# Storing a chunk of running maxima in seven parts, with new shares of picked columns, in a graph-network kernel

## The chip, the cores and the metric

One Trainium2 chip, one core. The metric is the device time of one execution in microseconds (us); the times before are the median of three runs.

## The reference, cut to what matters

Two rounds of message passing with maximum as the aggregate, over 12500 nodes of 96 features and 400000 edges that are sorted by destination, all in float32:

```python
def _egnn_conv(x, src, dst, edge_attr, W_msg, W_edge, W_root, b):
    msg = x[src] @ W_msg + edge_attr @ W_edge            # 400000 x 96
    agg = jax.ops.segment_max(msg, dst, num_segments=x.shape[0])
    agg = jnp.where(jnp.isneginf(agg), 0.0, agg)
    return agg + x @ W_root + b

h = jnp.maximum(_layernorm(x, axis=-1), 0.0)
c1 = leaky_relu(_egnn_conv(h, src, dst, edge_attr_32, W1_msg, W1_edge, W1_root, b1))
c2 = leaky_relu(_egnn_conv(c1, src, dst, edge_attr_32, W2_msg, W2_edge, W2_root, b2))
return x + c2
```

## The kernel before, in words

**Stages.** A norm stage over the nodes writes the table of messages x @ W_msg to DRAM; edge pass one goes over all edges; a middle node stage closes round one and writes the second table; edge pass two; a last node stage writes the output. Only the edge passes are touched.

**An edge pass.** Each of the 128 partitions holds 3125 consecutive edges, in CHUNKS = 125 chunks of T = 25 columns; a column is one edge on each partition, 128 x 96 values. Tiles of a chunk are in rings of RING = 3. For each column the pass needs the source node's message row, adds the attributes' product, and keeps a running maximum along the partition.

**Two ways to the source's message.** Columns below tg are gathered: GpSimd issues one indirect DMA for a column from the table into rows (L454). The columns from tg on are picked: an engine reads the node's address from the tile picks on one partition into registers (L282, `engine.load`), and copies one column of feat_t, 96 partitions x 1, for each of the 128 edges (L290) into pick_t, and TensorE multiplies it by W_msg (L616). POOL_COLUMNS lists the values of tg that the chunks cycle through, for pass one and two. Of the (25 - tg) x 128 picks of a chunk VectorE makes the first DVE_ROWS (144 in pass one, 208 in pass two), in batches of 8, and ScalarE the rest, in batches of 16 (the first two of 8). The last BARE = 2 chunks of a pass are gathered whole.

**VectorE** goes through the columns in order (L1039): one instruction for each takes the maximum of the running value plus a penalty and the bank of TensorE, and counts the semaphore columns. Behind a column it makes one batch of picks of the next chunk (slots_of spreads them; where there are more batches than columns, some columns have two), with the register load of the batch after it issued ahead. In pass one it also builds one-hot matrices for a histogram (L992, L996), at columns 0, 4 and 8, and adds the histogram (L1031) at the chunk's start.

**ScalarE** makes its picks of chunk k, then copies the turned attributes of chunk k + 1 out of PSUM (L767 to L770).

**TensorE** works in groups of 4 columns (QUADS, seven groups, the last of one column), in four banks: the attributes' product (L606), gathered rows added by an identity (L609), picked columns (L616). A group waits until VectorE has freed its bank.

**SyncE** issues the rest in a fixed order, for each chunk k from 3 on: ids and picks of chunk k (L339, L346; they wait for the gathers and picks of chunk k - 3), the attributes of chunk k (L352, 3200 bytes a partition; waits until chunk k - 3's are turned), the store of chunk k - 3 (L362; waits for all its 25 columns; 9600 bytes a partition), the penalties of chunk k (L357). The last chunk is stored in two parts, 20 columns and 5. A store is waited for by VectorE three chunks later, before it writes the same part of the ring, and by GpSimd at the seam (mend_seams), which follows the pass.

Of the kernel before, what the change touches and what calls it, by code (L numbers as in the profile page):

```python
# [37 lines left out]
N, D = 12500, 96  # L38
E, DE = 400000, 32
# [21 lines left out]
T = 25  # L61
RING = 3
CHUNKS = EPP // T
LAST = CHUNKS - 1
BARE = 2
POOL_COLUMNS = [[22], [22, 21]]
DVE_ROWS = [144, 208]
PICKS = 4
FROM = T - PICKS
SCRATCH = 8192  # L70
LOADED, ACT_LOADED = 8, 16
QUADS = [(4 * g, min(4, T - 4 * g)) for g in range((T + 3) // 4)]
NQ = len(QUADS)
TAIL = T - 5
HOT_PARTS = [(0, 9), (9, 17), (17, 25)]
BANK_OF = [0, 1, 2, 3, 0, 1, 2]

# [6 lines left out]
def wait_slot(engine, semaphore, count):  # L84


    if not isinstance(count, int) or count > 0:
        engine.wait_ge(semaphore, count)  # L88
# [28 lines left out]
assert P * EPP == E and CHUNKS * T == EPP and len(BANK_OF) == NQ and T % 4 == 1  # L117
assert P % ACT_LOADED == 0 and all(n % ACT_LOADED == 0 for n in DVE_ROWS)


def build(nc, x, src, dst, edge_attr, w_msg, w_edge, w_root, bias, out):
    with ExitStack() as ctx:  # L122
        def sb(name, shape, dt=F32):
            return ctx.enter_context(nc.sbuf_tensor(name, shape, dt))
# [7 lines left out]
        def sems(name, n):  # L132
            return [sem(f"{name}{i}") for i in range(n)]
# [6 lines left out]
        def by_group(a):  # L140
            return a.rearrange("(p q j) f -> p q (j f)", p=NP, q=NG)

        def by_chunk(a):
            return a.rearrange("(p k t) f -> p k (t f)", p=P, t=T)
# [4 lines left out]
        attr_chunks = by_chunk(edge_attr)  # L149
        run_chunks = by_chunk(run_rows[0:E, :])  # L150
# [20 lines left out]
        run = sb("run", [P, RING, T * D])  # L171
        attr = sb("attr", [P, RING, T * DE])
# [74 lines left out]
        class EdgePhase:  # L247

            def __init__(s, name, layer):
                shares = POOL_COLUMNS[layer]  # L250
                s.tg = [shares[k % len(shares)] for k in range(CHUNKS - BARE)] + [T] * BARE
                s.dve_from = [(tg - FROM) * P for tg in s.tg]
                s.act_from = [first + DVE_ROWS[layer] for first in s.dve_from]
                s.attr_loaded, s.ids_loaded = sems(name + "_attr_loaded", RING), sems(name + "_ids_loaded", RING)
# [62 lines left out]
        @block.sync  # L317
        def _(sp):
            x_groups = by_group(x)

            def load_x(to, it, b):


                for part in (slice(0, WIDE), slice(WIDE, NP)):
                    sp.dma_start(to[part, :], x_groups[part, NR * it + b, :]).then_inc(x_loaded[b], 16)


            def norm_loads(it):
                for b in range(NR):

                    wait_slot(sp, norm.ready, NR * (it - 1) + b + 1)
                    wait_slot(sp, pool_normed, NR * (it - 1) + b + 1)
                    load_x(x_in[:, b, :], it, b)

            def ids_loads(ph, k):

                c = k % RING
                wait_slot(sp, ph.gathered[c], gathers(ph, k - RING) if k >= RING else 0)
                sp.dma_start(ids[:, c, :], src_chunks[:, k, :]).then_inc(ph.ids_loaded[c], 16)  # L339
                if ph.tg[k] == T:  # L340
                    return

                wait_slot(sp, ph.picked_by_act, k - RING + 1)
                wait_slot(sp, ph.picked_by_dve, k - RING + 1)
                with nc.allow_non_contiguous_dma(reason="the addresses of a column onto one partition"):
                    sp.dma_start(picks[:, c, :].rearrange("o (t p) -> o t p", t=PICKS),  # L346
                                 pick_table[:, PICKS * k:PICKS * (k + 1)].rearrange("p t -> t p")).then_inc(ph.picks_loaded[c], 16)

            def attr_loads(ph, k):

                wait_slot(sp, ph.turned, 2 * (k - RING + 1))
                sp.dma_start(attr[:, k % RING, :], attr_chunks[:, k, :]).then_inc(ph.attr_loaded[k % RING], 16)  # L352

            def pen_loads(ph, k):

                wait_slot(sp, ph.columns, T * (k - RING + 1))
                sp.dma_start(pen[:, k % RING, :], penalty[:, T * k:T * (k + 1)]).then_inc(ph.pen_loaded[k % RING], 16)  # L357

            def edge_store(ph, k, first=0, last=T):
                c = k % RING  # L360
                sp.wait_ge(ph.columns, T * k + last)
                sp.dma_start(run_chunks[:, k, first * D:last * D], run[:, c, first * D:last * D]  # L362
                             ).then_inc(ph.stored[c], 16)

            def edge_pass(ph):
                for k in range(RING):
                    attr_loads(ph, k)
                if ph is edges[0]:
                    sp.wait_ge(consts_made, 1)
                for k in range(RING):  # L370
                    pen_loads(ph, k)
                for k in range(RING, CHUNKS):
                    ids_loads(ph, k)
                    attr_loads(ph, k)
                    edge_store(ph, k - RING)
                    pen_loads(ph, k)
                for k in range(CHUNKS - RING, LAST):
                    edge_store(ph, k)

                edge_store(ph, LAST, 0, TAIL)  # L380
                edge_store(ph, LAST, TAIL, T)

            def x_loads():
                def loads(it):
                    for b in range(NR):

                        wait_slot(sp, fin.stored[b], 16 * it)
                        load_x(msg_out[:, b, :], it, b)

                loads(0)  # L390
                with sp.Fori(1, NSTEPS) as it:
                    loads(it)

            norm_loads(0)
            with sp.Fori(1, NSTEPS) as it:
                norm_loads(it)
            sp.wait_ge(addresses_made, 1)
            sp.dma_start(pick_table, pick_addresses[:, :]).then_inc(table_stored, 16)
            sp.wait_ge(table_stored, 16)
            for k in range(RING):  # L400
                ids_loads(edges[0], k)
            edge_pass(edges[0])
            for k in range(RING):
                ids_loads(edges[1], k)
            edge_pass(edges[1])
            for b in range(NR):
                sp.wait_ge(mid.stored[b], 16 * NSTEPS)
            x_loads()
            for b in range(NR):
                sp.wait_ge(fin.stored[b], 16 * NSTEPS)  # L410
# [3 lines left out]
        def _(pool):  # L414
# [44 lines left out]
            def mend_seams(ph):  # L459

                for c in range(RING):
                    pool.wait_ge(ph.stored[c], 16 * (len(range(c, CHUNKS, RING)) + (c == LAST % RING)))
                pool.wait_ge(zero_stored, 32)
                pool.indirect_dma_start(out=seam_rows[:, :], out_offset=None, in_=run_rows,
                                        in_offset=bass.IndirectOffsetOnAxis(ap=seam_ids[:, 0:1], axis=0),
                                        ).then_inc(ph.seam_gathered, 16)
                pool.wait_ge(ph.seam_maxed, 1)
                pool.indirect_dma_start(out=run_rows,
                                        out_offset=bass.IndirectOffsetOnAxis(ap=seam_ids[:, 0:1], axis=0),
                                        in_=seam_max[:, :], in_offset=None).then_inc(ph.seam_stored, 16)  # L470
                pool.wait_ge(ph.seam_stored, 16)
# [28 lines left out]
        def _(pe):  # L500
# [74 lines left out]
            def edge_pass(ph, layer):  # L575
                def turn_attr(k):

                    c = k % RING
                    pe.wait_ge(ph.attr_loaded[c], 16 * (k // RING + 1))
                    wait_slot(pe, ph.copied, 3 * k)  # L580
                    for g, (t, n) in enumerate(QUADS):
                        into = turn_a if g < 4 else turn_b
                        tr = pe.transpose(into[0:n * DE, (g % 4) * P:(g % 4 + 1) * P],  # L583
                                          attr[:, c, t * DE:(t + n) * DE], ident[:, :])
                        if g in (3, NQ - 1):
                            tr.then_inc(ph.turned, 1)

                turn_attr(0)
                for k in range(CHUNKS):
                    c, tg = k % RING, ph.tg[k]  # L590
# [212 lines left out]
        def _(dve):  # L803
# [178 lines left out]
            def edge_pass(ph, layer):  # L982
# [35 lines left out]
                def step(k):  # L1018
                    c, nxt = k % RING, (k + 1) % RING
                    parts = picks_of(k + 1) if k < LAST else []  # L1020
                    dve.wait_ge(ph.pen_loaded[c], 16 * (k // RING + 1))

                    wait_slot(dve, ph.stored[c], 16 * (k // RING))
                    if parts:
                        dve.wait_ge(ph.picks_loaded[nxt], 16 * ((k + 1) // RING + 1))
                    ready = [addresses(dve, nxt, *part) for part in parts[:1]]
                    for t in range(T):
                        g, s = t // 4, t % 4
# [86 lines left out]
```

## Time and profile before

| | us |
|---|---|
| median of 3 runs (lowest, highest) | 7220.33 (7219.34, 7220.56) |
| profiled execution | 7216.9 |
| its span | 7215.2 |
| GpSimd busy in the span | 5386.0 (75%) |
| ScalarE busy | 6060.2 (84%) |
| VectorE busy | 5533.9 (77%) |
| TensorE matmuls busy | 4286.0 (59%) |

GpSimd's busy time is the time of its DMA instructions; about 0.30 us between two of them is "issue", its own time. Register loads are not counted as busy: where an engine is held up by one, it shows as idle time put down to "issue". In the rows PE is TensorE, DVE VectorE, ACT ScalarE, POOL GpSimd, SP SyncE.

### The profile page before, as it was taken

Reading aid. Unit: us, or ns where it says so; the run is one execution under the profiler, and the core shown is the slowest. Engines: PE = TensorE matmul, PEld = TensorE weight load, DVE = VectorE, ACT = ScalarE, POOL = GpSimd, SP = SyncE. Lnnn points to the kernel's source line nnn. Section 1 sums busy time; section 2 is a strip of 40 time slices with the busy share of each in tenths; the row PEclk is TensorE's granted clock in tenths of the full one; section 3 lists DMA queues with packets and bytes.
Section 4 is the critical chain, followed back from the end, with each engine's and each line's share of the span. In section 5 each row is a group of like instructions: output and inputs, shape, how many; then the busy total and the mean of one; then the engine's idle time right before and its main releaser. Section 6 shows DMA issues by size and latency. Waiting matters only on the chain. (4 is left out here: it accounts for less than half of the span.)

```text
span 7215.2 us, 159841 instructions
## 1 busy us (share of the span) xinstructions
PE 4286.0 (59%) x13988; PEld 2786.3 (39%) x13988; DVE 5533.9 (77%) x50892; ACT 6060.2 (84%) x59868; POOL 5386.0 (75%) x5705
## 2 busy tenths in 40 slices
PE   5666656666656665665665555556565555555554
PEld 4444444444444443444453333333333333333333
DVE  6888888888888888888547777777777777777773
ACT  5989998888888888888259899889889999998970
POOL 5777777777777777777677777777777777777776
PEclk9666666666666666666656666666666666666665
DMA  3343333333333433333333333333333343333333
GB/s 112 99 106 103 103 98 106 96 106 101 101 103 98 105 97 105 100 102 104 88 75 98 106 104 98 105 106 99 103 105 103 99 106 104 98 105 106 98 108 101
DMA packets 469372, 732.86 MB, mean 102 GB/s; under 512 B 300624, under 2 KB 313508, under 8 KB 436244
## 3 DMA queue, kind: packets, MB, share of 16 engines
q0 software_dynamic: 180960, 278.32, 18.6%
q1 hardware_dynamic: 277528, 426.43, 18.4%
q10 hardware_dynamic: 9756, 17.95, 0.8%
q14 instruction: 1016, 8.32, 0.4%
q8 instruction: 112, 1.84, 0.1%
HBM read 397.01 MB, written 322.05 MB: 100 GB/s over the span
## 5 line engine op out<-in xcount | busy, mean ns | idle before, releaser
L454 POOL DMA_INDIRECT rows<-msg_table,ids x5451 | 5155.4, 946 | 1689.9 <-issue 1671.0
L290 ACT COPY pick_t<-feat_t 96x1 f32 x58976 | 5774.8, 187 | 663.7 <-issue 618.7
L290 DVE COPY pick_t<-feat_t 96x1 f32 x43296 | 3125.9, 141 | 1039.7 <-issue 666.6
L606 PE MATMUL bank<-w_blocks,attr_t 128*128 128x384 f32 (+1 forms) x3500 | 1933.0, 645 | 2739.9 <-DVE run L1039 2021.4
L606 PEld LDWEIGHTS bank<-w_blocks,attr_t 128*128 128x128 f32 (+1 forms) x3500 | 797.4, 258 | 3558.0 <-DVE run L1039 1997.8
L1039 DVE SCALAR_TENSOR_TENSOR run<-run,pen,bank 128x96 f32<-128x96 f32 x6250 | 1893.7, 303 | 307.5 <-PE bank L609 231.6
L609 PE MATMUL bank<-rows,ident 128*128 128x384 f32 (+1 forms) x3008 | 1482.4, 583 | 0.0
L609 PEld LDWEIGHTS bank<-rows,ident 128*128 128x128 f32 x3008 | 756.4, 252 | 618.4 <-issue 396.1
L992 DVE TENSOR_TENSOR hot<-iota_bank,node_p 128x1125 bf16<-128x1125 f32 x375 | 462.5, 1233 | 0.4
L616 PE MATMUL bank<-w_msg,pick_t 96*128 96x96 f32 x1598 | 419.8, 398 | 0.0
L996 DVE TENSOR_TENSOR hot<-iota_bank,node_j 128x900 bf16<-128x900 f32 x375 | 379.9, 1013 | 0.0
L616 PEld LDWEIGHTS bank<-w_msg,pick_t 96*128 96x128 f32 x1598 | 361.2, 292 | 41.9 <-issue 41.7
L571 PEld LDWEIGHTS spare_bank<-hot 128*125 128x125 bf16 x3125 | 345.8, 221 | 10.5 <-DVE hot L996 2.8
L571 PE MATMUL spare_bank<-hot 128*125 128x100 bf16 x3125 | 338.4, 297 | 2.3 <-DVE hot L996 2.3
L583 PE MATMUL turn_a<-ident,attr 128*128 128x128 f32 x1000 | 264.5, 420 | 2.5 <-ACT attr_t L770 1.4
L481 POOL DMA_INDIRECT node_in<-run_rows,end_ids x200 | 196.5, 982 | 68.1 <-issue 55.8
L767 ACT COPY attr_t<-turn_a 128x512 f32<-128x512 f32 x250 | 143.7, 575 | 94.6 <-PE turn_a L583 94.6
L583 PEld LDWEIGHTS turn_a<-ident,attr 128*128 128x128 f32 x1000 | 216.1, 242 | 3.9 <-issue 2.3
L583 PE MATMUL turn_b<-ident,attr 128*128 128x128 f32 x750 | 211.2, 420 | 0.0
L891 DVE TENSOR_TENSOR node_in<-node_in,bank 125x480 f32<-125x480 f32 x40 | 26.2, 654 | 202.5 <-DMA node_in<-run_rows,end_ids 202.5
L537 PE MATMUL bank<-w_root,feat_t 97*125 97x96 f32 x400 | 100.3, 436 | 80.2 <-DVE node_in L891 80.2
L583 PEld LDWEIGHTS turn_b<-ident,attr 128*128 128x128 f32 x750 | 143.6, 203 | 0.0
(97 smaller groups left out, 831.1 us busy)
## 6 DMA issues: line engine op xcount, KB each, us to landing
run_rows<-run SPq DMA_DIRECT2D x248, 1200.0 KB
attr<-in_edge_attr SPq DMA_DIRECT2D x250, 400.0 KB
rows<-msg_table,ids POOLq DMA_INDIRECT x5451, 2.5
msg_table<-msg_out ACTq DMA_DIRECT2D x40, 234.4 KB
out<-msg_out ACTq DMA_DIRECT2D x20, 234.4 KB
rows<-in_x SPq DMA_DIRECT2D x20, 210.0 KB
msg_out<-in_x SPq DMA_DIRECT2D x20, 210.0 KB
ids<-in_src SPq DMA_DIRECT2D x250, 12.5 KB
```

The lines of the kernel that those rows point to most:

```text
L290: ins = copy(pick_t[:, c, at + n:at + n + 1], feat_bytes[:, bass.ds(address - feat_at, 4)].bitcast(F32))
L454: pool.indirect_dma_start(out=rows[:, c, t * D:(t + 1) * D], out_offset=None, in_=table, in_offset=bass.IndirectOffsetOnAxis(ap=ids[:, c, ...
L481: pool.indirect_dma_start(out=node_in[:, b, j * D:(j + 1) * D], out_offset=None, in_=run_rows, in_offset=bass.IndirectOffsetOnAxis(ap=end_ ...
L571: mm = pe.matmul(spare_bank[0:NP, 0:NODES], hot_p[:, t, :], hot_j[:, t, :], start=(t == 0), stop=(t == T - 1))
L583: tr = pe.transpose(into[0:n * DE, (g % 4) * P:(g % 4 + 1) * P], attr[:, c, t * DE:(t + n) * DE], ident[:, :])
L606: pe.matmul(to, attr_t[0:n * DE, c, g * P:(g + 1) * P], w_blocks[layer][0:n * DE, 0:n * D], start=True, stop=False)
L609: mm = pe.matmul(to[:, 0:rest * D], ident[:, :], rows[:, c, t * D:(t + rest) * D], start=False, stop=(t + n <= tg))
L616: mm = pe.matmul(to[:, (u - t) * D:(u - t + 1) * D], pick_t[:, c, (u - FROM) * P:(u - FROM + 1) * P], w_msgs[layer][:, :], start=False, st ...
L767: act.copy(attr_t[:, c, 0:4 * P], turn_a[:, 0:4 * P]).then_inc(ph.copied, 1)
L992: dve.tensor_tensor(hot_p[:, first:last, :], iota_bank[:, 0:NP].unsqueeze(1).to_broadcast([P, last - first, NP]), node_p[:, bass.ds(T * k ...
L996: ins = dve.tensor_tensor(hot_j[:, first:last, :], iota_bank[:, 0:NODES].unsqueeze(1).to_broadcast([P, last - first, NODES]), node_j[:, ba ...
L1039: dve.scalar_tensor_tensor(out=run[:, c, t * D:(t + 1) * D], in0=was, scalar=pen[:, c, t:t + 1], in1=bank[BANK_OF[g]][:, s * D:(s + 1) * D ...
```

## The change

POOL_COLUMNS becomes five values in pass one and three in pass two, DVE_ROWS grows by 16 in both passes. The store of every chunk goes in seven DMAs, one a quad of columns, each issued when its quad is done (1536 bytes a partition, the last 384). The attributes of the chunk three ahead are loaded in five DMAs of five columns (640 bytes a partition), one issued ahead of each of the first five parts of the store, where one DMA stood ahead of the store. Semaphore counts follow. The special case for the last chunk's store goes.

```diff
-POOL_COLUMNS = [[22], [22, 21]]
-DVE_ROWS = [144, 208]
+POOL_COLUMNS = [[22, 22, 22, 22, 21], [21, 22, 21]]
+DVE_ROWS = [160, 224]
...
-TAIL = T - 5
+ATTR_PARTS = 5
...
-            def attr_loads(ph, k):
+            def attr_loads(ph, k, parts=range(ATTR_PARTS)):
 
                 wait_slot(sp, ph.turned, 2 * (k - RING + 1))
-                sp.dma_start(attr[:, k % RING, :], attr_chunks[:, k, :]).then_inc(ph.attr_loaded[k % RING], 16)
+                for n in parts:
+                    at = slice(n * T // ATTR_PARTS * DE, (n + 1) * T // ATTR_PARTS * DE)
+                    sp.dma_start(attr[:, k % RING, at], attr_chunks[:, k, at]).then_inc(ph.attr_loaded[k % RING], 16)
...
-            def edge_store(ph, k, first=0, last=T):
-                c = k % RING
-                sp.wait_ge(ph.columns, T * k + last)
-                sp.dma_start(run_chunks[:, k, first * D:last * D], run[:, c, first * D:last * D]
-                             ).then_inc(ph.stored[c], 16)
+            def edge_store(ph, k):
+
+                for g, (t, n) in enumerate(QUADS):
+                    if k + RING < CHUNKS and g < ATTR_PARTS:
+                        attr_loads(ph, k + RING, [g])
+                    sp.wait_ge(ph.columns, T * k + t + n)
+                    sp.dma_start(run_chunks[:, k, t * D:(t + n) * D], run[:, k % RING, t * D:(t + n) * D]
+                                 ).then_inc(ph.stored[k % RING], 16)
...
                 for k in range(RING, CHUNKS):
                     ids_loads(ph, k)
-                    attr_loads(ph, k)
                     edge_store(ph, k - RING)
                     pen_loads(ph, k)
-                for k in range(CHUNKS - RING, LAST):
+                for k in range(CHUNKS - RING, CHUNKS):
                     edge_store(ph, k)
-
-                edge_store(ph, LAST, 0, TAIL)
-                edge_store(ph, LAST, TAIL, T)
...
-                    pool.wait_ge(ph.stored[c], 16 * (len(range(c, CHUNKS, RING)) + (c == LAST % RING)))
+                    pool.wait_ge(ph.stored[c], 16 * NQ * len(range(c, CHUNKS, RING)))
...
-                    pe.wait_ge(ph.attr_loaded[c], 16 * (k // RING + 1))
+                    pe.wait_ge(ph.attr_loaded[c], 16 * ATTR_PARTS * (k // RING + 1))
...
-                    wait_slot(dve, ph.stored[c], 16 * (k // RING))
+                    wait_slot(dve, ph.stored[c], 16 * NQ * (k // RING))
```

## Rows read from the trace of the kernel before

**Rows 1.** Windows: stretch, length, busy (instructions) of PE, PEld, DVE, ACT, POOL, clock, DMA.
```profile
86.40:3537.60 3451.20, 2100.61 (x7985) 1448.31 (x7985) 2863.86 (x21738) 2997.43 (x29895) 2611.57 (x2756) 0.68 0.38 101
3698.10:7061.40 3363.30, 1940.76 (x4967) 1109.02 (x4967) 2545.94 (x28652) 2983.78 (x29820) 2541.98 (x2694) 0.66 0.39 102
```

**Rows 2.** Groups by line, gathers, 200 to 3500 us, then 3750 to 6970 us.
```profile
L454 POOL DMA_INDIRECT rows<-msg_table,ids x2644 | 2494.9, 944 | 805.8 <-issue 804.0 <-PE bank L609 1.5 <-PE bank L616 0.3
...
L454 POOL DMA_INDIRECT rows<-msg_table,ids x2580 | 2434.4, 944 | 786.3 <-issue 782.6 <-PE bank L609 3.7
```

**Rows 3.** Groups by line, ScalarE's picks, 200 to 3500, 3750 to 6970, 300 to 1000 us.
```profile
L290 ACT COPY pick_t<-feat_t 96x1 f32 x28800 | 2820.1, 187 | 336.3 <-issue 314.8
...
L290 ACT COPY pick_t<-feat_t 96x1 f32 x28623 | 2803.0, 187 | 316.0 <-issue 293.7
...
L290 ACT COPY pick_t<-feat_t 96x1 f32 x6257 | 612.4, 187 | 66.7 <-issue 61.9
```

**Rows 4.** Groups by line, VectorE: two from 200 to 3500, one 3750 to 6970, one 215 to 425 us.
```profile
L1039 DVE SCALAR_TENSOR_TENSOR run<-run,pen,bank 128x96 f32<-128x96 f32 x3034 | 923.6, 304 | 211.2 <-PE bank L609 159.9 <-issue 7.1 <-DVE run L1039 0.5
...
L1031 DVE TENSOR_TENSOR hist<-hist,spare_bank 125x100 f32<-125x100 f32 x122 | 31.5, 259 | 56.6 <-issue 56.6
...
L1039 DVE SCALAR_TENSOR_TENSOR run<-run,pen,bank 128x96 f32<-128x96 f32 x2987 | 899.5, 301 | 25.0 <-PE bank L609 6.3 <-issue 5.0
...
L1039 DVE SCALAR_TENSOR_TENSOR run<-run,pen,bank 128x96 f32<-128x96 f32 x202 | 61.4, 304 | 3.1 <-PE bank L609 0.5
```

**Rows 5.** Loads of picks, 3750 to 6970 us, ns min/median/max; SyncE's longest wait, whole span.
```profile
L282 DVEq TENSOR_LOAD <-picks x3108: 591/593/2008, 3749.5 to 6969.4; - x195
L282 ACTq TENSOR_LOAD <-picks x1909: 543/1019/3342, 3749.6 to 6969.9; - x191
...
SPq L362 <- DVE run L1039: 5206.3, 250, 31.0
```

**Rows 6.** Windows, columns as in rows 1, the stretch of one store in pass two.
```profile
5022.30:5025.80 3.50, 3.50 (x6) 1.75 (x6) 0.79 (x12) 1.53 (x16) 2.59 (x4) 0.50 0.99 369
```

**Rows 7.** Timeline: start, length, engine, line; SyncE, VectorE, ScalarE around that store.
```profile
5021.47 0.33 SPq L362 DMA_DIRECT2D run_rows<-run  x1
...
5022.06 0.31 DVE L1039 SCALAR_TENSOR_TENSOR run<-run,pen,bank 128x96 f32<-128x96 f32 x1
5023.47 0.57 DVE L290 COPY pick_t<-feat_t 96x1 f32 x8 [1.09 <-issue]
5025.66 0.27 DVE L290 COPY pick_t<-feat_t 96x1 f32 x3 [1.62 <-issue]
...
5026.42 0.30 DVE L1039 SCALAR_TENSOR_TENSOR run<-run,pen,bank 128x96 f32<-128x96 f32 x1
...
5025.95 4.22 ACT L290 COPY pick_t<-feat_t 96x1 f32 x42 [2.12 <-issue]
```

**Rows 8.** Waits of VectorE, 7024 to 7066.2 us: us in total, times, longest.
```profile
DVE run L1039 <- PE bank L609: 24.4, 6, 12.1
```

**Rows 9.** Windows, columns as in rows 1, store of five columns at pass two's end.
```profile
7066.90:7067.30 0.40, 0.32 (x2) 0.32 (x3) 0.03 (x1) 0.00 (x0) 0.00 (x0) 1.00 0.81 312
7067.30:7067.70 0.40, 0.40 (x3) 0.40 (x4) 0.00 (x0) 0.00 (x0) 0.00 (x0) 1.00 1.04 303
```

**Rows 10.** Timeline of VectorE at pass two's start, and bare columns near its end.
```profile
3730.14 0.31 DVE L1039 SCALAR_TENSOR_TENSOR run<-run,pen,bank 128x96 f32<-128x96 f32 x1 [14.74 <-PE bank L609]
3730.97 0.57 DVE L290 COPY pick_t<-feat_t 96x1 f32 x8 [0.51 <-issue]
3731.84 0.57 DVE L290 COPY pick_t<-feat_t 96x1 f32 x8 [0.31 <-issue]
3732.34 0.30 DVE L1039 SCALAR_TENSOR_TENSOR run<-run,pen,bank 128x96 f32<-128x96 f32 x1
...
3733.26 0.30 DVE L1039 SCALAR_TENSOR_TENSOR run<-run,pen,bank 128x96 f32<-128x96 f32 x1
...
7014.70 9.10 DVE L1039 SCALAR_TENSOR_TENSOR run<-run,pen,bank 128x96 f32<-128x96 f32 x25
```

## The prediction

> **What bounds the kernel now.** The stretches come first [rows 1]: the two edge passes, 86.4 to 3537.6 us and 3698.1 to 7061.4 us, are 6814.5 of the span's 7215.2 us. The work in them goes chunk by chunk, 125 chunks of 25 columns a pass, and GpSimd issues one gather for each column that isn't picked. Inside either pass GpSimd waits for nothing but its own issue: 2644 gathers take 2494.9 us and 805.8 us ahead of them, 3300.7 / 2644 = 1.248 us each, and pass two gives (2434.4 + 786.3) / 2580 = 1.248 us [rows 2]. Nobody holds a gather up, so GpSimd sets the pace: 22 x 1.248 = 27.46 us a chunk in pass one, 21.5 x 1.248 = 26.84 us in pass two.
>
> The reader should see next how close the two engines behind it are, those that pick columns. ScalarE copies 28800 picks in the 3300 us of the first window and 28623 in the 3220 us of the second; at 240 a chunk that is 27.5 and 27.0 us a chunk. In pass one it starts late and catches up: 6257 in the 700 us from 300 us on, 26.85 us a chunk, are its need there [rows 3]. VectorE finishes 2987 columns in 3220 us of pass two, 26.95 us a chunk, and waits for TensorE only 6.3 us: it is full too. In pass one it waits 159.9 us for TensorE, 1.3 us a chunk, and where it still catches up, 202 columns in 210 us are 26.0 us a chunk [rows 4]. Pass two is a three-way tie. GpSimd decides it because the last two chunks have 25 gathers and no picks each: VectorE, which was late by then, waits 24.4 us for TensorE between them [rows 8].
>
> **Where both full engines lose time.** A pick's address comes by a register load from the tile picks. In pass two these take 0.593 us on VectorE (8 registers) and 1.019 us on ScalarE (16) in the median, but up to 2.008 and 3.342 us [rows 5]. The chunk at 5022 us shows where the long ones are. SyncE issues the store of a chunk at 5021.47; from 5022.3 to 5025.8 the DMA engines are full, share 0.99, 369 GB/s [rows 6]. In that stretch VectorE idles 1.09 + 1.62 us ahead of its pick copies and ScalarE 2.12 us. VectorE's first two columns of the chunk start 4.36 us apart, 5022.06 and 5026.42 [rows 7]; at the start of the pass, with no store ahead, the same pair is 2.20 us apart, 3730.14 and 3732.34 [rows 10]. So I take 2.0 us a chunk as what the store costs VectorE in pass two, and 1.9 us for ScalarE in both passes, a little under the 2.12 us of this chunk. In pass one VectorE is at the histogram and the one-hots when the store runs; its idle time ahead of the histogram, 56.6 us over 120 chunks [rows 4], bounds it at 0.47 us, and I take 0.3.
>
> **The change, part by part.**
> 1. Fewer gathers. Pass one: 123 x 22 + 50 = 2756 become 24 x 109 + 66 + 50 = 2732. Pass two: 2695 become 41 x 64 + 50 = 2674. That is 24 x 1.248 = 30.0 us and 21 x 1.248 = 26.2 us off GpSimd, 56.2 in all; its pace becomes 27.21 and 26.63 us a chunk. TensorE gets 0.2 of a pick column more a chunk; VectorE's 6.3 us of waiting for it in pass two [rows 4] show it ahead, and cover that.
> 2. VectorE takes two more batches of eight a chunk. With no column between them batches come 0.87 us apart, 3730.97 to 3731.84; with a column, 0.92 us, 3732.34 to 3733.26 [rows 10]. In pass two every column has a batch already, so two are extra: 2 x 0.87 = + 1.75 us. In pass one 18 batches become 20, in columns that had none; a bare column is some 0.36 us (9.10 us for 25) [rows 10]: 2 x (0.92 - 0.36) = + 1.1 us.
> 3. ScalarE's 240 picks a chunk become 249.6 and 245.3, at 612.4 / 6257 = 0.098 us each [rows 3]: + 0.9 and + 0.5 us.
> 4. The store in seven. The long hold goes: - 2.0 us for VectorE in pass two, - 0.3 in pass one, - 1.9 for ScalarE. Each part brings a short one; call their sum over a chunk h on VectorE and s on ScalarE. No row shows a part of four columns beside register loads. The low bound is nothing, if every part falls between loads; below nothing is excluded, since the long hold is already taken off whole. The high bound: a store of five columns near the end fills the DMA engines from 7066.9 to about 7067.7 [rows 9], 0.8 us, so four columns 0.65 us; a load inside the long store runs some 3.4 times slower (2.008 for 0.593 [rows 5]), so a part costs at most 0.65 x 0.7 = 0.45 us, six of them 2.7 us a chunk. For VectorE the phase is fixed, as the column itself releases the part: issue 5021.47, DMA engines full at 5022.3, 0.85 us later [rows 6, 7], about one beat of 0.92 us. A load fills 0.59 of that beat, so the packets come near the end of one load and are mostly through when the next has begun. I take h = 0.2 us, near the low end. ScalarE has no such phase and is in a load two thirds of its time (1.02 of 16 x 0.098 us): 6 x 0.45 x 0.66 = 1.8 at most; I take s = 1.2.
> 5. SyncE issues ten more DMAs a chunk, about 0.35 us each [rows 7], some 4 us of 27; it waits 5206.3 us for VectorE in the span [rows 5], which hides them. Behind each wait on columns stand the next parts, then pen, ids and picks of later chunks; these come after the last column, as before. The attributes' last part is issued two thirds through a store and used a chunk later: nothing, unless SyncE fell behind the columns, which it doesn't at two issues in four columns (3.7 us).
> 6. Larger counts on semaphores cost nothing. The last store has one column, not five: about 0.5 us earlier in each pass, - 1 us.
>
> **The sum.** Pass two: VectorE needs 26.95 - 2.0 + 1.75 + 0.2 = 26.9 us a chunk, ScalarE 27.0 - 1.9 + 0.5 + 1.2 = 26.8, GpSimd 26.63. Over 122 chunks VectorE's end moves by 122 x (26.9 - 26.95) = - 6 us, and the 24.4 us that it now waits in the last two chunks lie in front of it: - 30 us, further than GpSimd's - 26.2. So GpSimd's term stands. Pass one: VectorE 26.0 - 0.3 + 1.1 + 0.2 = 27.0, ScalarE 26.85 - 1.9 + 0.9 + 1.2 = 27.05, GpSimd 27.21: GpSimd again. The profiled execution took 7216.9 us (span 7215.2): 7216.9 - 56.2 - 1 = 7160, plus 4 us for the start of pass one, where both others begin a chunk late. The runs' median, 7220.3, is 3.4 us above the profiled one: **7167 us**, - 0.7%.
>
> **Two rules to weigh.** "DMA: Bandwidth & Descriptors" of the Trainium skill, section Bandwidth, advises transfers of 1 MiB or more; this change cuts 1.2 MB into parts of 196 KB. Here the short store ran at 303 to 312 GB/s beside 369 for the long one [rows 6, 9]. By the rule stores would be slower, and the sum the same, since nobody waits for one.
> The page "SBUF — State Buffer" of the Trainium skill, section SBUF: two separate sides, holds that DMA transfers and engine accesses can't contend. The idle times beside the store [rows 7] speak against it for register loads. By the rule there would be no long hold to remove, which is rival 3.
>
> **Rivals.**
> 1. *Each part holds VectorE anew*, the one that ends slower. If the tail of the load in flight must wait until the part is through, each costs about 0.35 us: h = 2.1, 28.8 us a chunk in pass two. Its end moves by 122 x (28.8 - 26.95) - 24.4 = + 201 us, pass one gives 30: 7391. At h = 1.2, 27.9 us: + 92 - 30, 7282. It decides from h = 0.7, where 122 x 0.45 - 24.4 = + 30 eats pass one's gain. For it: the phase that I rely on is a tenth of a microsecond wide. Against it: the part is shorter than a beat.
> 2. *ScalarE becomes the bound.* With s = 1.9, as much as now, it needs 27.75 us in pass one and 27.5 in pass two: with the same room of 24.4 us, 122 x 0.54 - 24.4 = + 41, less 30, and 122 x 0.5 - 24.4 = + 37: 7268. For it: more picks on a full engine. Against it: short holds overlap loads less than a long one, in which a load always waits.
> 3. *The store isn't what holds the loads.* Then 2.0 us stay, 1.75 come: 28.7 us on VectorE, + 189 - 30: 7379. Against it: the match in time [rows 6, 7].
> 4. *In between*: h = 0.5 to 0.8 gives 27.2 to 27.5 us, + 6 to + 43 less 30: 7196 to 7233.
>
> **How the numbers follow.** Forecast, with h up to 0.4 (7190): 0.50. Rival 4: 0.18, rival 1: 0.18, rival 2: 0.09, rival 3: 0.05. No change is 0.2%, 14.4 us, about what a measurement of this kernel can tell apart. Rival 4 puts 0.05 below and 0.11 within it, rival 2's mild side 0.02 each: faster 0.57, same 0.13, slower 0.30. The floor is GpSimd's, 7160 less a few us. The upper end, 7330, is h = 1.6 and leaves out the worst of rivals 1 and 3.
>
> **What would show it.** Right: 5406 gathers at 1.248 us with GpSimd waiting for issue alone; VectorE's longest loads near 1 us; no idle time above 1 us ahead of its copies at a chunk's start; columns in pass two at 26.6 to 26.9 us a chunk. Wrong: columns over 27.2 us a chunk, gathers that wait for TensorE's messages, VectorE without its wait in the last two chunks (rival 1); ScalarE below 245 picks in 27 us while VectorE waits for TensorE (rival 2).

## The result and the profile after

| | before, us | after, us |
|---|---|---|
| median (lowest, highest) | 7220.44 (7219.34, 7220.69) | 7354.53 (7347.35, 7358.36) |
| profiled execution, its span | 7216.9, 7215.2 | 7354.1, 7352.4 |
| pass one, first gather's start to last gather's end | 3452.1 | 3437.5 |
| from there to pass two's first gather | 159.6 | 164.4 |
| pass two, first gather's start to last gather's end | 3364.3 | 3511.9 |
| the rest | 152.8 | 152.2 |

The kernel is slower: ratio 1.0185, 95% interval 1.0167 to 1.0202. The forecast was 0.7% faster. The time that came is in pass two, + 147.6 us; pass one gives back 14.6 us of the 30 that were expected. The stretches, first of the kernel before, then of the changed one, with the columns of [rows 1]; [rows 1] end where the last gather starts, these end 0.9 us later, where it ends:

```profile
86.40:3538.50 3452.10, 2100.61 (x7985) 1448.31 (x7985) 2863.86 (x21738) 2997.43 (x29895) 2612.47 (x2756) 0.68 0.38 101
...
3698.10:7062.40 3364.30, 1940.76 (x4967) 1109.02 (x4967) 2546.57 (x28654) 2983.78 (x29820) 2542.92 (x2695) 0.66 0.39 102
...
86.40:3523.90 3437.50, 2123.24 (x8013) 1449.48 (x8013) 2955.43 (x23679) 3104.90 (x30999) 2590.25 (x2732) 0.70 0.40 101
...
3688.30:7200.20 3511.90, 1900.87 (x5005) 1098.40 (x5006) 2685.39 (x30608) 3073.15 (x30540) 2522.86 (x2674) 0.65 0.39 98
```

The gathers are as few as the change says, 2732 and 2674, but they no longer run through. The groups by line of the changed kernel from 3800 to 6900 us, gathers and VectorE's columns; [rows 2] and [rows 4] answer to them:

```profile
L455 POOL DMA_INDIRECT rows<-msg_table,ids x2358 | 2224.8, 943 | 876.8 <-issue 692.5 <-PE bank L617 183.7 <-PE bank L610 0.6
L1040 DVE SCALAR_TENSOR_TENSOR run<-run,pen,bank 128x96 f32<-128x96 f32 x2734 | 823.3, 301 | 46.6 <-issue 33.5 <-PE bank L610 11.7
```

VectorE finishes 2734 columns in 3100 us, 3100 x 25 / 2734 = 28.35 us a chunk, and GpSimd, which could do 26.63, waits 183.7 us for TensorE's messages, that is for banks and rows that VectorE hasn't worked off. VectorE waits for TensorE 11.7 us only. The wait of 24.4 us in the last two chunks [rows 8] is gone; here is all that VectorE waits for from 7135 to 7206.2 us:

```profile
DVE pick_t L290 <- issue: 5.7, 16, 0.6
DVE run L1040 <- issue: 0.5, 1, 0.5
```

The line of the loads of picks, 3750 to 7120 us, and what one part of a store does to them (timelines of SyncE and VectorE, the load, ns min/median/max):

```profile
L282 DVEq TENSOR_LOAD <-picks x3327: 591/594/1855, 3750.1 to 7119.3; - x196
L282 ACTq TENSOR_LOAD <-picks x1943: 543/1021/2187, 3750.1 to 7118.6; - x195
...
5031.73 0.30 DVE L1040 SCALAR_TENSOR_TENSOR run<-run,pen,bank 128x96 f32<-128x96 f32 x1
...
5032.06 0.33 SPq L367 DMA_DIRECT2D run_rows<-run  x1
...
L282 DVEq TENSOR_LOAD <-picks x1: 836/836/836, 5032.5 to 5032.5; - x1
...
5033.37 0.57 DVE L290 COPY pick_t<-feat_t 96x1 f32 x8 [0.42 <-issue]
5034.24 0.57 DVE L290 COPY pick_t<-feat_t 96x1 f32 x8 [0.30 <-issue]
```

The column ends at 5032.03 and its part is issued at 5032.06. The load that starts at 5032.5 would end at 5033.1; the part's packets come at about 5032.9, and the load takes 0.836 us. The copies behind it start 0.42 us late. The windows show the packets: the DMA share goes from 0.08 to 1.01 within 0.2 us.

```profile
5032.80:5032.90 0.10, 0.10 (x2) 0.06 (x1) 0.10 (x1) 0.10 (x3) 0.10 (x1) 1.00 0.08 31
5032.90:5033.00 0.10, 0.10 (x2) 0.10 (x1) 0.05 (x1) 0.10 (x3) 0.10 (x1) 1.00 0.65 246
5033.00:5033.10 0.10, 0.10 (x3) 0.10 (x2) 0.00 (x0) 0.10 (x3) 0.02 (x1) 1.00 1.01 384
```

The last row of the timeline is a second batch behind the same column, 0.87 us after the first; the new shares add two such batches a chunk.

### The profile page after: what moved, and what is told of

It reads as the page before. It is cut to its first block, busy times and chain, and to the rows that moved or that the text cites. A ratio compares the mean times of both kernels' runs of the same rounds, so it can differ in the third digit from the quotient of the medians.

```text
span 7352.4 us, 168840 instructions
## 1 busy us (share of the span) xinstructions
PE 4276.7 (58%) x14078; PEld 2781.6 (38%) x14078; DVE 5776.0 (79%) x54828; ACT 6256.9 (85%) x61692; POOL 5340.6 (73%) x5660
## 4 chain that ended last, share of the span: by engine, by line
DVE 55%; issue 17%; ACT 16%; DVEq 6%; POOL 2%; PE 1%; ACTq 1%; DMA 1%; POOLq 0%; SPq 0%
DVE pick_t L290 34%; ACT pick_t L290 16%; DVE run L1040 15%; DVEq L282 6%; DVE hot L993 3%; DVE hot L997 3%; POOL node_in L482 2%; ACTq L282 1%; DMA node_in<-run_rows,end_ids 1%; PE bank L527 1%; POOL rows L455 0%; PE bank L607 0%; ACT attr_t L770 0%; PE bank L610 0%; DVE node_in L895 0%
## 5 line engine op out<-in xcount | busy, mean ns | idle before, releaser
L290 ACT COPY pick_t<-feat_t 96x1 f32 x60800 | 5965.0, 187 | 524.8 <-issue 476.6
L290 DVE COPY pick_t<-feat_t 96x1 f32 x47232 | 3409.6, 141 | 1128.0 <-issue 750.8
L610 PE MATMUL bank<-rows,ident 128*128 128x384 f32 (+1 forms) x3008 | 1452.8, 573 | 0.0
L617 PE MATMUL bank<-w_msg,pick_t 96*128 96x96 f32 x1688 | 460.3, 406 | 202.4 <-ACT pick_t L290 202.4
L617 PEld LDWEIGHTS bank<-w_msg,pick_t 96*128 96x128 f32 x1688 | 384.6, 294 | 256.9 <-ACT pick_t L290 214.8
```

The costliest lines, as they stand in the source:

```text
L290: ins = copy(pick_t[:, c, at + n:at + n + 1], feat_bytes[:, bass.ds(address - feat_at, 4)].bitcast(F32))
L610: mm = pe.matmul(to[:, 0:rest * D], ident[:, :], rows[:, c, t * D:(t + rest) * D], start=False, stop=(t + n <= tg))
L617: mm = pe.matmul(to[:, (u - t) * D:(u - t + 1) * D], pick_t[:, c, (u - FROM) * P:(u - FROM + 1) * P], w_msgs[layer][:, :], start=False, st ...
```

## The experiments

The theory after the result, A: a part of the store holds VectorE's register loads anew, so that seven cost little less than one long store, and the two added batches then make VectorE the bound. The rivals: the parts themselves are dearer than the long store; something else than reading the tile holds the loads. For each run "VectorE's step" is 3100 x 25 over its columns from 3800 to 6900 us in pass two, from rows like the second one above: 2879 of them before, 26.92 us.

### The two halves of the change, and what does the holding

**Store and attributes in parts, shares of before.**

```diff
-POOL_COLUMNS = [[22, 22, 22, 22, 21], [21, 22, 21]]
-DVE_ROWS = [160, 224]
+POOL_COLUMNS = [[22], [22, 21]]
+DVE_ROWS = [144, 208]
```

> The changed kernel with the shares of before (22, and 22/21 gathered columns, 144 and 208 rows on VectorE): the stores in seven and the attributes in five alone. Theory A (each part of the store holds VectorE's register loads anew, together about 1.7 us a chunk in pass two, little less than the 2.0 us of the one long hold; the two added batches of 0.87 us are what makes VectorE the bound): VectorE needs 28.36 - 1.75 = 26.6 us a chunk, under GpSimd's 26.84, so the time is that of before, 7216 to 7222 us. Theory B (the parts themselves are the cost, dearer than the one hold): VectorE's columns in pass two over 27.2 us a chunk, 7250 us or more.

7215.3 us, ratio 0.9995 (0.9986 to 1.0005): the time of before, as A says. VectorE and GpSimd, 3800 to 6900 us:

```profile
L455 POOL DMA_INDIRECT rows<-msg_table,ids x2484 | 2343.9, 944 | 757.2 <-issue 753.5 <-PE bank L610 3.7
L1040 DVE SCALAR_TENSOR_TENSOR run<-run,pen,bank 128x96 f32<-128x96 f32 x2887 | 869.5, 301 | 90.5 <-PE bank L610 76.1 <-issue 12.9
```

GpSimd sets the pace, 2484 gathers as before the change, and VectorE now waits 76.1 us for TensorE where it waited 3.3 in the same window before. The window holds 2887 / 25 = 115 chunks, so that is (76.1 - 3.3) / 115 = 0.63 us of room a chunk. That is what the split gives, and two more batches ask for 1.75.

**The new shares, store in one.** The kernel before with the two constants of the change.

```diff
-POOL_COLUMNS = [[22], [22, 21]]
-DVE_ROWS = [144, 208]
+POOL_COLUMNS = [[22, 22, 22, 22, 21], [21, 22, 21]]
+DVE_ROWS = [160, 224]
```

> The kernel before with only the new shares. Theory A: VectorE needs 26.92 + 1.75 = 28.7 us a chunk in pass two, its end moves by 122 x 1.75 - 24.4 = + 189 us; in pass one ScalarE needs 26.85 + 0.93 = 27.8 us, + 47 - 30 us; about 7420 us, so that the seven parts save some 70 us at these shares. Theory B (parts dearer than the one hold): below the changed kernel's 7354 us, towards 7200.

7441.3 us, ratio 1.0308 (1.0291 to 1.0325). VectorE's step is 3100 x 25 / 2699 = 28.71 us. So at the new shares the split saves 87 us (7441 - 7354), and the shares cost 221.

```profile
L1039 DVE SCALAR_TENSOR_TENSOR run<-run,pen,bank 128x96 f32<-128x96 f32 x2699 | 812.8, 301 | 19.1 <-issue 4.5 <-PE bank L609 2.2
```

**The parts read DRAM in place of the tile run.** The same DMAs in number, bytes, descriptors and waits; the running maxima are not stored.

```diff
-                    sp.dma_start(run_chunks[:, k, t * D:(t + n) * D], run[:, k % RING, t * D:(t + n) * D]
+                    sp.dma_start(run_chunks[:, k, t * D:(t + n) * D],
+                                 x[0:n * P, :].rearrange("(p q) f -> p (q f)", q=n)
```

> The changed kernel, each part of a store copying as many bytes out of the tensor x in DRAM in place of the tile run, with the same descriptors, waits and semaphores; the running maxima are not stored. It tells whether reading the tile is what holds the register loads, or the DMA engines' and SyncE's work. Theory A: VectorE's loads all near 0.6 us, pass two at GpSimd's 26.63 us a chunk, 7163 us. Rival 3 of the prediction (something else than the store holds the loads): pass two stays at 28.4 us a chunk, 7350 us.

7158.7 us in one execution. GpSimd runs through and VectorE's step is 3100 x 25 / 2886 = 26.85 us:

```profile
L456 POOL DMA_INDIRECT rows<-msg_table,ids x2484 | 2343.8, 944 | 757.1 <-issue 751.3 <-PE bank L618 3.4 <-PE bank L611 2.4
L1041 DVE SCALAR_TENSOR_TENSOR run<-run,pen,bank 128x96 f32<-128x96 f32 x2886 | 869.4, 301 | 20.9 <-issue 7.1 <-PE bank L611 0.5
L282 DVEq TENSOR_LOAD <-picks x3232: 591/593/1371, 3800.0 to 6899.2; - x191
L282 ACTq TENSOR_LOAD <-picks x1887: 543/1019/1876, 3799.1 to 6898.4; - x189
```

What the DMA engines moved in the whole span, in the changed kernel and in this one:

```profile
DMA packets 827715, 731.39 MB, mean 99 GB/s; under 512 B 371872, under 2 KB 736500, under 8 KB 826260
...
DMA packets 827715, 731.39 MB, mean 102 GB/s; under 512 B 371872, under 2 KB 736500, under 8 KB 826260
```

It is reading the tile that holds the loads, not SyncE's issues, the DMA engines' time or the writes to DRAM: these are all still there. It also gives a base for the hold: 28.71 - 26.85 = 1.86 us a chunk for one store, 28.35 - 26.85 = 1.50 us for seven. A little of a hold is left in the base itself: summed over all of VectorE's loads from 3800 to 6900 us, the time beyond the median load is 0.15 us a chunk here. What holds those few loads stays open.

**The attributes whole, stores in seven.** One DMA ahead of the first part (the loop over five goes, the semaphore count with it).

```diff
-                    if k + RING < CHUNKS and g < ATTR_PARTS:
-                        attr_loads(ph, k + RING, [g])
+                    if k + RING < CHUNKS and g == 0:
+                        attr_loads(ph, k + RING)
```

> The changed kernel with the attributes loaded in one DMA ahead of the first part of a store. Theory A: writes into the tiles hold no register load, so the time stays within 10 us of 7354 us. Rival: half of the short holds come from the attributes' parts that run beside the store's; then VectorE gains 0.5 us a chunk or more in pass two, 7290 us or less.

7371.2 us, ratio 1.0215 (1.0198 to 1.0232), 17 us above the changed kernel and so outside the 10 us that A allowed, though the two intervals still touch (1.0202 and 1.0198). The rival is out: loads into the tile in parts don't cost, if anything they save a little. Its profiled execution, the fastest of its four, is 8.5 us longer than the changed kernel's, and none of that is in pass two: 3511.0 us from the first gather's start to the last one's end, against 3511.9. Pass one is 6.1 us longer, and the stage between the passes 3.

### How the hold depends on the parts

**Store in three,** of 8, 8 and 9 columns; the counts of the semaphore follow.

```diff
+STORES = [(0, 8), (8, 8), (16, 9)]
...
-                for g, (t, n) in enumerate(QUADS):
-                    if k + RING < CHUNKS and g < ATTR_PARTS:
-                        attr_loads(ph, k + RING, [g])
+                for g, (t, n) in enumerate(STORES):
+                    if k + RING < CHUNKS:
+                        attr_loads(ph, k + RING, range(5)[2 * g:2 * g + 2])
```

> The changed kernel with the store in three parts of 8, 8 and 9 columns, the attributes' five parts ahead of them in pairs. Theory A (what the loads lose follows the time for which a store reads the tile, not the number of stores): one store cost VectorE 1.85 us a chunk in pass two (28.71 against 26.86 us), seven cost 1.5; three cost 1.6 to 1.8, so 28.5 us a chunk, 7370 us (7355 to 7400). Rival (each store has a fixed price, the tail of one load): three parts cost under 1.0 us, 27.8 us a chunk, 7290 us or less.

7398.9 us, ratio 1.0247 (1.0230 to 1.0264), VectorE's step 3100 x 25 / 2727 = 28.42 us: a hold of 1.57 us. One, three and seven parts cost 1.86, 1.57 and 1.50 us. A fixed price for each store, which would have put three parts under 1.0, is out: the number of stores hardly matters as long as each is issued right behind its column.

**The parts 0.2 us later.**

```diff
                     sp.wait_ge(ph.columns, T * k + t + n)
+                    for _ in range(3):
+                        apart(sp)
                     sp.dma_start(run_chunks[:, k, t * D:(t + n) * D], run[:, k % RING, t * D:(t + n) * D]
```

`apart` is one increment of a semaphore that nobody waits for.

> The changed kernel with three semaphore increments on SyncE between the wait for a quad's columns and its store: each part starts some 0.2 us later, everything else the same. In the changed kernel one VectorE load of pass two is held by each part, 0.32 to 0.39 us. Theory A1 (phase matters: the packets come in the last 0.2 us of a load, and 0.2 us later they would miss it and meet only the first 0.3 us of the next): VectorE's step in pass two falls from 28.4 to about 27.9 us a chunk, 7300 us. Theory A2 (a part holds the loads for its own time wherever it falls, since in a beat of 0.91 us with 0.59 us of load no place of 0.65 us is free): 28.2 to 28.6 us a chunk, 7335 to 7375 us.

7267.7 us, ratio 1.0065 (1.0048 to 1.0082): 87 us less than the changed kernel for three semaphore increments a part. VectorE's step is 27.59 us, a hold of 0.74 us in place of 1.50. The part leaves 0.21 us behind its column, which ends at 5033.44, where it left 0.03 us behind in the changed kernel:

```profile
5033.14 0.30 DVE L1042 SCALAR_TENSOR_TENSOR run<-run,pen,bank 128x96 f32<-128x96 f32 x1
...
5033.65 0.33 SPq L369 DMA_DIRECT2D run_rows<-run  x1
...
L1042 DVE SCALAR_TENSOR_TENSOR run<-run,pen,bank 128x96 f32<-128x96 f32 x2809 | 846.0, 301 | 54.2 <-issue 41.8 <-PE bank L612 10.7
```

So phase matters, as A1 says, and more than A1 asked for (27.9 us). The load whose tail the changed kernel caught now ends before the packets come. From 3800 to 6900 us of the changed kernel 475 loads start 0.4 to 0.6 us after a part's issue, and they take 0.25 us more than the median on average; with three increments the same loads start 0.2 to 0.4 us after it, 471 of them, and take 0.01 us more.

**Seven increments.**

```diff
-                    for _ in range(3):
+                    for _ in range(7):
```

> The changed kernel with seven increments on SyncE ahead of each store's part: some 0.45 us later than in the changed kernel, 0.25 us later than with three. Theory A1 (phase): the packets now come just ahead of VectorE's next load, which meets them for 0.3 us and more; a part costs some 0.3 us again, VectorE's step in pass two 28.2 to 28.6 us a chunk, 7330 to 7380 us. Theory A3 (later is better whatever the phase, for instance since SyncE's work is spread): at or under the 27.6 us a chunk and 7268 us of three increments.

7279.3 us, ratio 1.0085 (1.0070 to 1.0100). VectorE's step is 3100 x 25 / 2776 = 27.92 us, a hold of 1.07 us: back up by 0.33 us from three increments, but not to the 28.2 that A1 expected. Between "as bad again" and "later is better" it is neither; that there is a best place between the loads is borne out, how deep the next load is held was overrated. It is that next load that is held now: those that start 0.8 to 1.0 us after the issue take 0.22 us more than the median. Pass one gained here for another reason, below.

**The hold counted load by load.** The steps can be checked against the loads themselves. For every register load of VectorE from 3800 to 6900 us, take the time beyond the median load (0.593 to 0.595 us), add these up and divide by the chunks of the window; what is left of the step should then be the same in every run with these shares:

| store | step, us | loads held, us a chunk | step less hold |
|---|---|---|---|
| in one | 28.71 | 2.01 | 26.70 |
| in three | 28.42 | 1.72 | 26.70 |
| in seven (the changed kernel) | 28.35 | 1.64 | 26.71 |
| in seven, attributes whole | 28.34 | 1.63 | 26.71 |
| in seven, three increments | 27.59 | 0.87 | 26.72 |
| in seven, seven increments | 27.92 | 1.18 | 26.74 |
| parts out of DRAM | 26.85 | 0.15 | 26.70 |

It is, within 0.04 us. So the held loads are all of the difference between these kernels in pass two. In the kernel before they are held for 2.02 us a chunk.

### Where VectorE and ScalarE have room

**208 picks on VectorE in pass two,** the other 16 on ScalarE (`DVE_ROWS = [160, 208]`).

> The changed kernel with 208 picks on VectorE in pass two, as before, and so 16 more on ScalarE (261 a chunk). Theory A: VectorE is relieved to 26.6 us a chunk, but ScalarE, which needs about 26.9 us at 245 picks, gets 16 x 0.098 = 1.6 us more: 28.4 us a chunk, the same time, 7340 to 7370 us: the gathers taken off GpSimd find no free engine. Rival (ScalarE has room in pass two): 7200 to 7250 us.

7409.1 us in one execution, 39 us above the top of what was expected. The place is as expected, the size isn't: groups by line and TensorE's waits, 3800 to 6900 us,

```profile
L290 ACT COPY pick_t<-feat_t 96x1 f32 x28005 | 2744.1, 187 | 270.3 <-issue 250.1
...
PE bank L617 <- ACT pick_t L290: 857.0, 100, 16.4
```

ScalarE makes 28005 picks in 3100 us; at 261.3 a chunk that is 28.9 us. TensorE waits 857.0 us for its picks. The gathers that come off GpSimd find no free engine on either side. The size has a second cause: SyncE stands waiting for ScalarE's picks, so that 66% of pass two's parts are issued more than 1 us behind their columns, and VectorE's loads are held for 1.97 us a chunk in place of 1.64.

**VectorE's loads of 16 in place of 8** (DVE_LOADED = 16).

```diff
-                    return batches(ph.dve_from[k], ph.act_from[k]) if ph.tg[k] < T else []
+                    return ([(at, DVE_LOADED) for at in range(ph.dve_from[k], ph.act_from[k], DVE_LOADED)]
+                            if ph.tg[k] < T else [])
```

> The changed kernel with VectorE's picks in batches of 16 in place of 8, so that a chunk of pass two has 14 register loads of about 1.02 us in place of 28 of 0.59, behind its first 14 columns. Theory A (VectorE's instruction stream is the bound, and a register load stands in it for its whole time): 28 x 0.593 - 14 x 1.02 = 2.3 us a chunk less, and parts of the store after column 14 meet no load, another 1 us less: VectorE needs some 25 us, GpSimd sets 26.63 us a chunk in pass two; what remains is pass one, where ScalarE needs 27.6 against 27.2: 7180 us, between 7160 and 7200. Rival (VectorE is bound by its engine, not by its stream): the same 94% busy work is left, over 7300 us.

7645.6 us, ratio 1.0591 (1.0574 to 1.0609). The expectation missed by far, on the wrong side. Its timeline:

```profile
4999.97 1.06 DVE L291 COPY pick_t<-feat_t 96x1 f32 x16 [0.59 <-issue]
5000.95 0.30 DVE L1042 SCALAR_TENSOR_TENSOR run<-run,pen,bank 128x96 f32<-128x96 f32 x1
5001.17 1.05 DVE L291 COPY pick_t<-feat_t 96x1 f32 x16
5002.15 4.00 DVE L1042 SCALAR_TENSOR_TENSOR run<-run,pen,bank 128x96 f32<-128x96 f32 x11
...
5009.70 0.30 DVE L1042 SCALAR_TENSOR_TENSOR run<-run,pen,bank 128x96 f32<-128x96 f32 x1
5010.38 1.06 DVE L291 COPY pick_t<-feat_t 96x1 f32 x16 [0.38 <-issue]
5011.36 0.30 DVE L1042 SCALAR_TENSOR_TENSOR run<-run,pen,bank 128x96 f32<-128x96 f32 x1
...
L1042 DVE SCALAR_TENSOR_TENSOR run<-run,pen,bank 128x96 f32<-128x96 f32 x2577 | 789.8, 306 | 211.9 <-PE bank L611 153.3 <-DVE run L1042 1.4
```

A batch of 16 with its column takes 1.66 us (5009.70 to 5011.36), 0.16 less than two of 8 with theirs, but 11 columns now stand bare at the end, 4.00 us. With batches of 8 a column hides in the beat of a batch; the expectation counted loads and forgot the columns that lose their cover. The last row, 3800 to 6900 us, adds that VectorE now waits 153.3 us for TensorE, 1.5 us a chunk. The run doesn't tell the engine and its stream apart.

### Versions that are faster than before

**Three increments, fewer gathers in pass one only:** `POOL_COLUMNS = [[22] * 9 + [21], [22, 21]]`, `DVE_ROWS = [160, 208]`.

> The parts 0.19 us later as in the run before (three increments), with 21.9 gathered columns a chunk in pass one (nine of 22, one of 21) at 160 rows on VectorE, and pass two with the shares of before (21.5 columns, 208 rows). It asks whether the split can pay with shares that no engine is too full for. Theory A: pass one GpSimd 27.33 us a chunk, ScalarE at 237 picks 26.4, VectorE 27.0, so 13 gathers x 1.248 = 16 us less; pass two GpSimd's 26.84, VectorE 27.6 - 1.75 = 25.9, no change; 7203 us, ratio 0.998. Rival (the holds in pass one make VectorE or ScalarE the bound again): 7215 us or more.

7199.2 us, ratio 0.9972 (0.9962 to 0.9983), as expected within 4 us.

**Seven increments, the change's shares in pass one, those of before in pass two:** `POOL_COLUMNS = [[22, 22, 22, 22, 21], [22, 21]]`, `DVE_ROWS = [160, 208]`.

> Seven increments ahead of each part, the changed kernel's shares in pass one (21.8 gathered columns, 160 rows), those of before in pass two (21.5, 208). With seven increments the changed kernel's pass one ended at 3513.3 us against 3543.6 before, the 30 us that 24 gathers fewer can give. Theory A: that gain stays, and pass two is GpSimd's at 26.84 us a chunk with VectorE at 27.9 - 1.75 = 26.2: 7188 us, ratio 0.9958. Rival (the seven increments' gain in pass one was that run's luck, ScalarE decides as in the run with three): 7205 us or more.

7187.2 us, ratio 0.9960 (0.9946 to 0.9973), as expected within 1 us. In pass two VectorE waits for TensorE 108.1 us, so it has room, and GpSimd runs through:

```profile
L457 POOL DMA_INDIRECT rows<-msg_table,ids x2484 | 2343.9, 944 | 757.2 <-issue 753.9 <-PE bank L612 3.4
L1042 DVE SCALAR_TENSOR_TENSOR run<-run,pen,bank 128x96 f32<-128x96 f32 x2887 | 868.3, 301 | 117.4 <-PE bank L612 108.1 <-issue 7.7
```

## Why the prediction was wrong

**What bounds the kernel** was read rightly: GpSimd sets the time before, the other two are close behind, and register loads under a store are where they lose time. That reading the tile is what does it was only a match in time then, and is shown by the copy out of DRAM.

**Part 4, the value h = 0.2, is the step that failed.** In the prediction's own terms, 26.95 - 2.0 + 1.75 + h = 28.35, h was 1.65 us a chunk, and the loads counted one by one say 1.64. The bounds, nothing and 2.7 us, held it; the value was taken near the low end. The argument was that the packets come near the end of one load and are mostly through when the next begins. The first half is the trap: "near the end" is still inside. The load at 5032.5 us with 0.2 us to go took 0.836 us. Three increments, 0.18 us, get the packets past that tail and halve the hold, so a good place was there and the distance to it misjudged by less than 0.2 us. It was written down as the weak point of the forecast, in rival 1, and yet given half of the chance.

**The other terms of pass two.** The long hold was put at 2.0 us and is 2.0, counted load by load. The two added batches cost what was said: the sum without a hold was 26.95 - 2.0 + 1.75 = 26.7, and the table's last column has 26.70 to 26.74. GpSimd's 56.2 us and the last store's 1 us are borne out together by the 7158.7 us of the copy out of DRAM, against 7160 in the sum. So h carries the error of pass two: the prediction's formula for the end gives 122 x (28.35 - 26.95) - 24.4 = + 146 us, and + 147.6 were measured.

**Pass one** was forecast at GpSimd's pace, 30 us less, and gave 14.6 to its last gather. Rows of ScalarE's picks and of the gathers, and TensorE's wait, 200 to 3500 us of the changed kernel:

```profile
L290 ACT COPY pick_t<-feat_t 96x1 f32 x29907 | 2933.2, 187 | 265.4 <-issue 243.6
L455 POOL DMA_INDIRECT rows<-msg_table,ids x2632 | 2483.7, 944 | 817.0 <-issue 788.9 <-PE bank L617 28.2
...
PE bank L617 <- ACT pick_t L290: 198.8, 52, 10.6
```

The term s, 1.2 us, was too small here. Counted as above for ScalarE from 200 to 3500 us, its loads are held for 1.91 us a chunk before, as the prediction took it (1.9), and for 1.59 in the changed kernel. That makes its need 26.85 - 1.9 + 0.9 + 1.59 = 27.44 us, over GpSimd's 27.21, where 27.05 was the sum. In pass two the count is 1.13, and there 1.2 was right. Over the runs with these shares the gain of pass one falls as this hold grows: 29.7 us at 1.40 (seven increments, where the gathers wait 4.0 us), 20.0 at 1.55 and 14.6 at 1.59 (the changed kernel's pass one, in two kernels), 8.5 at 1.64 (attributes whole) and at 1.69 (three increments); with the store in one and in three the holds are 1.99 and 2.02, and pass one takes 26.6 and 28.6 us more than before. VectorE is full there too: it waits 0.4 us for TensorE, where it waited 159.9 before, and its loads are held for 1.30 us against 0.38. Its hold doesn't order the gains (1.13 us with three increments, 1.15 with seven), which speaks for ScalarE, but no run takes the hold off one engine alone. Why seven increments hold ScalarE's loads less than three stays open.

**Part 5, SyncE,** was said to have time in plenty. In pass two it has: 98 of 100 parts leave 27 or 28 ns behind their columns, so the phase is as fixed as the prediction said. In pass one it hasn't. Of 1108.8 us of waiting for ScalarE's picks ahead of L346, where the kernel before had 195.2, 1106.1 fall from 200 to 3500 us. The parts of the chunk in work stand queued behind that wait, and 31% of pass one's are issued more than 1 us late.

**Rivals.** Rival 1 happened, between its two prices: h = 1.2 gave 7282 and 2.1 gave 7391; 1.64 measured, 7354.5. By its formula 1.64 gives 7335, and most of the rest is pass one's gain, of which half didn't come. It had 0.18. Rival 2 has a share in pass one only; with 16 more picks on ScalarE it shows in pass two. Rival 3 is out. Of the signs named beforehand, columns over 27.2 us a chunk, gathers waiting for messages and no wait in the last two chunks all show.

**The two rules.** "SBUF — State Buffer" of the Trainium skill, section SBUF: two separate sides, keeps DMA and engine accesses apart; for register loads the runs disagree, 28.35 against 26.85 us a chunk by nothing but whether the parts read the tile, and the measurement decides. "DMA: Bandwidth & Descriptors" of the Trainium skill, section Bandwidth, speaks for transfers of 1 MiB and more; parts of 196 KB left the time where it was at the shares of before (ratio 0.9995), as nobody waits for a store.

## What to carry to other kernels

When an interruption is cut into pieces that are released by the interrupted engine itself, work out where in its beat each piece falls, to a tenth of a microsecond, before calling the pieces hidden; and if the answer hangs on such a distance, give the case in which they hit at least the chance of the other. Measure the room that a relief gives with the old shares first, and only then hand new work to the engines: here the hold fell by 0.37 us a chunk (2.01 to 1.64) and the work handed over was 1.75. A delay of a fraction of a beat can be worth as much as the split itself: 87 us each at the new shares. And where one queue issues the pieces behind waits for several engines, look whether they still leave in time in every stage.

## What the runs showed of the hardware

- A DMA that reads SBUF holds register loads from SBUF on VectorE and ScalarE. Counted on VectorE in pass two: 2.01 us of 28.71 a chunk with one 1.2 MB store, 1.64 with seven parts, 0.15 with the same DMAs out of DRAM; on ScalarE 2.02, 1.13 and 0.11. The attributes' and picks' loads, which write tiles, still ran in that last kernel.
- A register load takes 0.593 us for 8 and 1.099 us for 16 registers on VectorE (batches of 16), 1.02 us for 16 on ScalarE, and the copies that need it wait behind it: 0.42 us of idle time where a load took 0.836 us.
- From the issue of a part, 0.03 us behind its column, to its first packets it takes 0.83 us in the median of pass two. Three semaphore increments on SyncE, some 0.06 us each, moved the parts by 0.18 us and the kernel by 87 us.
